# Expert weights in six pieces each, a new order of SyncE's requests, and a schedule searched again over wider drawings

## The chip, the cores and the metric

The kernel runs on one core of one Trainium2 chip. The metric is the device time of one execution in microseconds; lower is better. Before the change it is 1114.56 us, the median of three runs (1109.82 to 1116.76).

## What is computed

One decoder layer over `x` of 4 sequences x 512 tokens x 512 features, all in float32: attention with 64 compressed features, a selective scan over the 512 steps (512 channels x 16 states, gated by the layer-normed `x`), and a feed-forward block with a shared expert and 32 routed experts. The last block, cut to its core:

```python
topk_idx, topk_w = _gate(x, gate_w, gate_bias)          # 4 of 32 experts for each of the 2048 tokens
# _moe: the tokens of expert e stand in a buffer of CAP = 128 rows
buf = jnp.zeros((E, CAP, H)).at[flat_e, slot].set(x_rep, mode='drop')
h = silu(einsum('ech,ehf->ecf', buf, w1)) * einsum('ech,ehf->ecf', buf, w3)
ob = einsum('ecf,efh->ech', h, w2)                       # then back to the tokens, weighted, and summed
shared = silu(x @ shared_gate) * (x @ shared_up) @ shared_down
return out + shared
```

## The kernel before

**Two stages.** In the first (to about 868 us) the kernel works through the four sequences ("batches" b = 0 to 3). The recurrence is a hardware scan along time: for each batch 64 steps, each one state of 128 channels, go over the engines (decay on ScalarE, line 1112; input on GpSimd, line 868; the scan on VectorE, line 1442, and times C, line 1451; sums on TensorE, line 1683). Attention, norms, the router and the shared expert of the batches are fitted in between. The second stage is the loop over the 32 experts.

**Order of the first stage.** Every piece of work is a job (task, batch, index). `needs()` lists what each must wait for, `COST` gives its time on its engine, `LANDS` what a DMA takes beyond that, and `place()` puts the jobs one after the other on each engine. `schedule()` tries several rankings, among them some made from costs that are stretched by random factors, and keeps the order with the earliest planned end. The order says only in which sequence each engine does its jobs; at run time they wait for semaphores.

**The end of the first stage.** For batch 3: `y_gate` (line 1306) ends the scan's gating; then come layer norm, transposes (line 1546), the router's `logits` (TensorE, line 1625), `route` on VectorE (lines 1329 to 1388, with `chosen` at line 1370), `earlier` (TensorE, lines 1635 to 1638, counts the tokens that come before), `slots` (VectorE, to line 1416), and 16 `scatter` DMAs by GpSimd (line 856), which write the token rows into the DRAM buffer `rows_dram`. Beside them TensorE makes the shared expert: `ffn_gate` and `ffn_up` (line 1650) for 4 column blocks f and `ffn_down` (line 1663) for 4 token tiles. Each is cut into two halves of 2 matmuls of 128x512, which stand as 4 in the trace, since a float32 matmul takes two passes. `ffn_add` is line 1434. Column block f needs `shared` piece f (line 718), the down product two `down` pieces (line 725). There are two buffers, so `shared` 2 may only be asked for when `ffn_up` 0 is done, and the first piece of a batch when `ffn_down` of the batch before is done.

**SyncE** asks for all plain DMAs, in one queue, and stands still at each request until its semaphore is reached. Expert weights are 12 KB for each of 128 partitions (1.5 MB an expert), in 13 buffers that overlay the scan's tiles. So the first ten may be asked for after `y_gate` of batch 3 (`early`: 6 at once, `early_rest`: 4 later), three more after the last `ffn_down` (`late`), and the other 19 one by one as experts are done. `store` (line 729) writes the finished tokens to `out`.

**The expert loop.** For expert e TensorE turns the rows (line 1708), makes gate and up (line 1718), turns the hidden values (line 1735) and makes the down product (line 1745). VectorE copies it into one of four buffers (line 1470), and GpSimd adds it to `out` by an indirect DMA (line 883). The add of expert e waits for that of e-1, and the first one waits until all stores have landed. VectorE's copy of the token numbers (line 1483) waits for the add of four experts before. After each down product SyncE asks for the rows of expert e+4 (line 756) and the weights of e+13 (line 507).

## Time and profile before

| | us |
|---|---|
| median of the runs | 1114.56 |
| profiled execution, device time | 1114.55 |
| its span from first to last instruction | 1112.8 |

| engine | busy us | share of the span |
|---|---|---|
| TensorE | 876.7 | 79% |
| VectorE | 793.1 | 71% |
| GpSimd | 553.6 | 50% |
| ScalarE | 479.8 | 43% |

| last part of the chain that ended last | share of the span |
|---|---|
| the adds of the experts (DMA, line 883) | 17% |
| loads of shared weights (DMA, line 718) | 2% |
| stores of the tokens (DMA, line 729) | 1% |
| scatter of the rows (DMA, line 856) | 1% |

Over the span the DMA engines move 109.82 MB. A busy share is a mean over stages: the chain that ended last tells which work each stage waited for.

### The profile page before, as it was taken

Reading aid. Unit: us, or ns where it says so; the run is one execution under the profiler, and the core shown is the slowest. Engines: PE = TensorE matmul, PEld = TensorE weight load, DVE = VectorE, ACT = ScalarE, POOL = GpSimd, SP = SyncE. Lnnn points to the kernel's source line nnn. Section 1 sums busy time; section 2 is a strip of 40 time slices with the busy share of each in tenths; the row PEclk is TensorE's granted clock in tenths of the full one; section 3 lists DMA queues with packets and bytes.
Section 4 is the critical chain, followed back from the end, with each engine's and each line's share of the span. In section 5 each row is a group of like instructions: output and inputs, shape, how many; then the busy total and the mean of one; then the engine's idle time right before and its main releaser. Section 6 shows DMA issues by size and latency. Waiting matters only on the chain. (4 is left out here: it accounts for less than half of the span.)

```text
span 1112.8 us, 11552 instructions
## 1 busy us (share of the span) xinstructions
PE 876.7 (79%) x3258; PEld 491.7 (44%) x3258; DVE 793.1 (71%) x1425; ACT 479.8 (43%) x869; POOL 553.6 (50%) x507
## 2 busy tenths in 40 slices
PE   4676778587998887679869889978859698888991
PEld 1145433364554444555434556444524344333440
DVE  5489898999789999997999899999541122222330
ACT  2674485648654537376437664643200111111220
POOL 5485454865336898653448886367305012221222
PEclk8666688757679998666869996979879899999996
DMA  6440000000001222000001111001646998897542
GB/s 242 181 179 19 19 20 20 0 1 1 1 0 39 77 85 103 22 1 1 20 0 48 54 61 48 20 19 42 277 161 234 345 338 275 270 293 221 97 76 38
DMA packets 35711, 109.82 MB, mean 99 GB/s; under 512 B 7200, under 2 KB 7904, under 8 KB 31552
## 3 DMA queue, kind: packets, MB, share of 16 engines
q1 hardware_dynamic: 25920, 97.71, 24.2%
q0 software_dynamic: 9728, 11.37, 5.9%
q8 instruction: 27, 0.44, 0.2%
q14 instruction: 36, 0.29, 0.1%
HBM read 84.59 MB, written 38.80 MB: 111 GB/s over the span
## 5 line engine op out<-in xcount | busy, mean ns | idle before, releaser
L868 POOL TENSOR_TENSOR ex_w<-ex_w 128x512 f32<-128x512 f32 x256 | 332.9, 1316 | 221.8 <-DVE ex_w L1442 210.3
L1442 DVE TENSOR_TENSOR_SCAN ex_w<-bank,ex_w 128x512 f32<-128x512 f32 x256 | 303.0, 1207 | 3.1 <-POOL ex_w L868 1.2
L1112 ACT ACTIVATE bank<-ex_w,a_neg 128x512 f32<-128x512 f32 x256 | 175.3, 688 | 192.0 <-DVE ex_w L1442 188.3
L1683 PE MATMUL bank<-cf,ex_w 128*128 128x128 f32 x1024 | 188.4, 318 | 3.4 <-DVE ex_w L1451 3.4
L1674 PE MATMUL bank<-late,cb 96*128 96x512 bf16 x256 | 117.5, 462 | 78.2 <-DVE ex_w L1451 78.0
L1683 PEld LDWEIGHTS bank<-cf,ex_w 128*128 128x128 f32 x1024 | 154.5, 167 | 52.6 <-issue 34.2
L1451 DVE TENSOR_TENSOR ex_w<-ex_w,bank 128x512 f32<-128x512 f32 x256 | 164.6, 671 | 8.9 <-PE bank L1683 5.1
L883 POOL DMA_INDIRECT out<-base,ex_token x32 | 49.4, 1545 | 199.0 <-DVE ex_token L1483 143.3
L1650 PE MATMUL bank<-ex_w 128*128 128x512 f32 x256 | 127.2, 632 | 21.6 <-DMA ex_w<-shared_w 14.3
L1718 PE MATMUL bank<-ex_w,late 128*128 128x512 f32 x256 | 126.3, 618 | 1.5 <-ACT late L1127 1.5
L1483 DVE CAST ex_token<-late 128x1 uint32<-128x1 f32 x32 | 4.9, 152 | 130.9 <-DMA out<-base,ex_token 130.9
L856 POOL DMA_INDIRECT rows_dram<-ex_w,slot_i x64 | 64.2, 1003 | 67.7 <-DVE slot_i L1416 52.5
L1674 PEld LDWEIGHTS bank<-late,cb 96*128 96x128 bf16 x256 | 27.8, 109 | 128.0 <-DVE ex_w L1451 115.3
L1650 PEld LDWEIGHTS bank<-ex_w 128*128 128x128 f32 x256 | 48.8, 201 | 73.6 <-issue 61.6
L1718 PEld LDWEIGHTS bank<-ex_w,late 128*128 128x128 f32 x256 | 47.8, 197 | 49.9 <-issue 49.9
L1140 ACT COPY late<-bank 128x256 f32<-128x256 f32 x32 | 11.9, 373 | 119.2 <-PE bank L1735 119.2
L1663 PE MATMUL bank<-ex_w 128*128 128x512 f32 x128 | 60.4, 609 | 2.5 <-issue 1.6
L1745 PE MATMUL bank<-ex_w,late 128*128 128x512 f32 x128 | 60.3, 594 | 0.5 <-ACT late L1140 0.5
L1546 PE MATMUL bank<-cf,ex_w 128*128 128x128 f32 x232 | 42.2, 314 | 19.1 <-ACT ex_w L922 8.7
L1175 DVE SCALAR_TENSOR_TENSOR ex_w<-late,chn_w,ex_w 128x512 f32<-128x512 f32 x48 | 46.0, 958 | 6.8 <-ACT ex_w L932 6.0
L1546 PEld LDWEIGHTS bank<-cf,ex_w 128*128 128x128 f32 x232 | 30.8, 160 | 38.3 <-issue 19.5
L1524 PE MATMUL bank<-ex_w 128*128 128x512 f32 x64 | 34.0, 665 | 10.0 <-DMA cb<-const_b 6.9
(175 smaller groups left out, 1209.2 us busy)
## 6 DMA issues: line engine op xcount, KB each, us to landing
ex_w<-expert_w SPq DMA_DIRECT2D x32, 1536.0 KB, 8.5
ex_w<-shared_w SPq DMA_DIRECT2D x24, 512.0 KB, 3.9
rows_dram<-ex_w SPq DMA_DIRECT2D x1, 8448.0 KB, 25.1
late<-rows_dram SPq DMA_DIRECT2D x32, 264.0 KB, 3.2
base<-x_in SPq DMA_DIRECT2D x4, 1024.0 KB, 6.9
ex_w<-x_in SPq DMA_DIRECT2D x16, 256.0 KB, 2.7
out<-base SPq DMA_DIRECT2D x16, 256.0 KB, 3.0
ex_w<-ctx_t SPq DMA_DIRECT2D x4, 512.0 KB, 3.9
```

Of the source, the lines that this page charges most:

```text
L856: nc.gpsimd.indirect_dma_start(out=rows_dram, out_offset=bass.IndirectOffsetOnAxis(ap=slot_i[:, j:j + 1], axis=0), in_=rowx[:, j // TOPK, ...
L868: nc.gpsimd.tensor_tensor(scan_in[:, k % N_DBU, :], dtu[:, c, :], b_all[:, n, :], ALU.mult).then_inc(S["scan_in"], 1)
L1112: nc.scalar.activation(decay_ps[k % N_DA][:, :], dt_of(b, c), ACT.Exp, scale=a_neg[:, c, n:n + 1]).then_inc(S["decay"], 1)
L1442: V.tensor_tensor_scan(state[:, k % N_H, :], decay_ps[k % N_DA][:, :], scan_in[:, k % N_DBU, :], 0.0, ALU.mult, ALU.add).then_inc(S["scan" ...
L1451: V.tensor_tensor(state_c[:, k % N_HC, :], state[:, k % N_H, :], cb_ps[k % N_CB][:, :], ALU.mult).then_inc(S["times_c"], 1)
L1546: last = nc.tensor.transpose(ps[:, k * P:(k + 1) * P], src(k), ident)
L1650: last = MM(ps[:, :], shw[:, f % 2, which, k * P:(k + 1) * P], xT[:, k, :], start=(k == 0), stop=(k == KD - 1))
L1663: last = MM(ps[:, :], hT[:, f, t * P:(t + 1) * P], sh_down[:, f * D:(f + 1) * D], start=(f == 0), stop=(f == KF - 1))
L1674: MM(cb_ps[k % N_CB][:, :], pick[:, NS + n:NS + n + 1].to_broadcast([96, P]), bc_parts[:, b % 2, :], start=True, stop=True).then_inc(S["c_ ...
L1683: ins = MM(y_ps[:, t * P:(t + 1) * P], src[:, t * P:(t + 1) * P], ident, start=first and t == 0, stop=last and t == TT - 1, is_transpose=True)
L1718: last = MM(hid_ps[e % N_X][:, :], rowsT[:, e % N_X, k * P:(k + 1) * P], ex_w[:, e % N_W, k * F2:(k + 1) * F2], start=(k == 0), stop=(k == ...
L1745: last = MM(down_ps[e % N_X][:, :], hT_e[:, e % N_X, k * P:(k + 1) * P], ex_w[:, e % N_W, KD * F2 + k * D:KD * F2 + (k + 1) * D], start=(k ...
```

## The change

Four things change.

1. `load_expert` asks for the 12 KB of a partition in six DMAs of 2 KB a partition (256 KB each) instead of one of 1.5 MB. TensorE waits for the sum of all six.
2. `early` and `early_rest` become ten jobs, one for each expert. Their `needs` put experts 0 and 1 ahead of the first shared weights of batch 3, 2 to 5 behind them, and 6 to 9 between the later ones.
3. `needs` puts the stores of batch 3 behind the first four loads of rows, and `late` behind the stores.
4. `schedule()` runs 16 rounds instead of 6 and stretches costs by 0.7 to 1.3 instead of 0.85 to 1.15, from another seed. So the order of the first stage changes on all engines.

```diff
-JUSTIFIED, ROUNDS = 8, 6
+JUSTIFIED, ROUNDS = 8, 16
...
-        "store": [("ffn_add", b, i)],
+        "store": [("ffn_add", b, i)] + ([("rows", b, N_R - 1)] if b == B - 1 else []),
...
-        "early": [("y_gate", B - 1, CH - 1)], "early_rest": [("early", B - 1, 0), ("down", B - 1, 1)],
+        "early": [("y_gate", B - 1, CH - 1)] + [("shared", B - 1, 1), ("shared", B - 1, 2), ("shared", B - 1, 3), ("down", B - 1, 0), ("down", B - 1, 1)][:max(0, i - N_EARLY + 2) if i >= N_EARLY else int(i >= 2)],
...
-        "late": [("ffn_down", B - 1, TT - 1), ("rows", B - 1, N_R - 1)],
+        "late": [("ffn_down", B - 1, TT - 1), ("rows", B - 1, N_R - 1), ("store", B - 1, TT - 1)],
...
-            STRETCH[task] = draw.uniform(0.85, 1.15)
+            STRETCH[task] = draw.uniform(0.7, 1.3)
...
         def load_expert(sp, e, j):
-            sp.dma_start(ex_w[:, j, :], expert_w[bass.ts(e, P), :]).then_inc(w_in[j], 16)
+            for i in range(PIECES):
+                part = slice(i * WCOLS // PIECES, (i + 1) * WCOLS // PIECES)
+                sp.dma_start(ex_w[:, j, part], expert_w[bass.ts(e, P), part]).then_inc(w_in[j], 16)
...
-                        pe.wait_ge(w_in[e % N_W], 16 * (e // N_W + 1))
+                        pe.wait_ge(w_in[e % N_W], 16 * PIECES * (e // N_W + 1))
```

SyncE's requests around the end of the first stage, before (`expert_w` are expert weights, `shared_w` the shared expert's, `out<-base` stores, `late<-rows_dram` rows of experts; the first row here is `store` 0 of batch 2):

```order
L729 DMA out<-base 128x512
L507 DMA ex_w<-expert_w 128x3072 x6
L729 DMA out<-base 128x512 x2
L718 DMA ex_w<-shared_w 128x1024 x2
L729 DMA out<-base 128x512
L718 DMA ex_w<-shared_w 128x1024 x2
L725 DMA ex_w<-shared_w 128x1024 x2
L507 DMA ex_w<-expert_w 128x3072 x4
L756 DMA late<-rows_dram 128x528
L729 DMA out<-base 128x512
L756 DMA late<-rows_dram 128x528 x3
L729 DMA out<-base 128x512 x2
```

In the kernel before, three experts (line 507, x3) and then the last store follow on this. The same place after the change (six pieces make an expert; lines 510, 721, 728, 732 and 755 answer to 507, 718, 725, 729 and 756):

```order
L732 DMA out<-base 128x512 x2
L510 DMA ex_w<-expert_w 128x512 x12
L721 DMA ex_w<-shared_w 128x1024 x2
L732 DMA out<-base 128x512 x2
L510 DMA ex_w<-expert_w 128x512 x24
L721 DMA ex_w<-shared_w 128x1024
L510 DMA ex_w<-expert_w 128x512 x6
L721 DMA ex_w<-shared_w 128x1024
```

Only two experts now stand ahead of the first shared weights of batch 3, and four more behind them. Further down, one expert stands between each two of the remaining shared pieces; then come the four loads of rows, all four stores, and the three experts of `late` as the last.

TensorE at the end of batch 3's scan, before (1663 is `ffn_down` of batch 2, 1546 x4 a turn of the gate, 1546 x16 the turns of the normed tokens, 1625 `logits`, 1650 gate and up of the shared expert of batch 3, 1635 the start of `earlier`, 1683 state sums):

```order
L1546 MATMUL bank<-cf,ex_w 128x128 x4
L1683 MATMUL bank<-cf,ex_w 128x128 x4
L1663 MATMUL bank<-ex_w 128x512 x2
L1546 MATMUL bank<-cf,ex_w 128x128 x4
L1663 MATMUL bank<-ex_w 128x512 x10
L1546 MATMUL bank<-cf,ex_w 128x128 x16
L1625 MATMUL bank<-gw,ex_w 128x32 x16
L1650 MATMUL bank<-ex_w 128x512 x12
L1635 MATMUL bank<-chosen,cb 128x32
```

And after the change (each line number is one less):

```order
L1545 MATMUL bank<-cf,ex_w 128x128 x4
L1682 MATMUL bank<-cf,ex_w 128x128 x4
L1662 MATMUL bank<-ex_w 128x512 x2
L1545 MATMUL bank<-cf,ex_w 128x128 x4
L1662 MATMUL bank<-ex_w 128x512 x4
L1545 MATMUL bank<-cf,ex_w 128x128 x16
L1649 MATMUL bank<-ex_w 128x512 x2
L1624 MATMUL bank<-gw,ex_w 128x32 x16
L1649 MATMUL bank<-ex_w 128x512 x10
L1634 MATMUL bank<-chosen,cb 128x32
```

After the last turn of the gate, batch 2's down product has 4 matmuls left instead of 10; the first half of the shared expert's gate now stands ahead of `logits`, with its wait for shared weights.

## Rows read from the trace of the kernel before

**Rows 1.** Windows of all engines: us, each engine's busy us, clock, DMA share, GB/s

```profile
0.00:787.00 787.00, 620.97 (x2505) 369.44 (x2506) 705.79 (x1132) 429.32 (x760) 486.29 (x455) 0.79 0.14 47
889.00:1024.00 135.00, 115.16 (x333) 53.49 (x331) 34.53 (x111) 24.81 (x56) 26.38 (x18) 0.96 0.89 289
1024.00:1112.70 88.70, 64.40 (x196) 30.92 (x196) 22.17 (x69) 14.56 (x33) 23.06 (x15) 0.89 0.41 69
```

**Rows 2.** Chain that ended last, 787 to 890: start us, us, what

```profile
787.02 8.60 PE bank L1663 x20
795.64 22.25 DMA ex_w<-shared_w
818.03 12.00 PE bank L1650 x24
...
854.71 13.00 DMA rows_dram<-ex_w,slot_i
...
873.63 14.49 DMA out<-base
...
889.02 6.54 DMA out<-base,ex_token
```

**Rows 3.** Timeline, start us, us, engine, line, instruction, of the last batch's router and first expert

```profile
798.52 5.24 PE L1625 MATMUL bank<-gw,ex_w 128*128 128x32 f32 x32 [0.88 <-ACT ex_w L1037]
...
811.14 1.02 DVE L1370 TENSOR_REDUCE chosen<-hot 128x128 bf16<-128x512 f32 x1
...
829.85 0.18 PE L1635 MATMUL bank<-chosen,cb 128*128 128x32 bf16 x1
...
862.52 0.69 DVE L1434 TENSOR_TENSOR base<-base,bank 128x512 f32<-128x512 f32 x1 [1.03 <-PE bank L1663]
...
885.02 0.69 DVE L1470 COPY base<-bank 128x512 f32<-128x512 f32 x1 [0.80 <-PE bank L1745]
```

**Rows 4.** Timeline of SyncE's DMA queue, start us, us, what is asked for

```profile
787.86 3.10 SPq L507 DMA_DIRECT2D ex_w<-expert_w  x6
...
896.63 0.32 SPq L756 DMA_DIRECT2D late<-rows_dram  x1
...
902.44 0.32 SPq L756 DMA_DIRECT2D late<-rows_dram  x1
...
931.59 0.43 SPq L507 DMA_DIRECT2D ex_w<-expert_w  x1
...
939.59 0.43 SPq L507 DMA_DIRECT2D ex_w<-expert_w  x1
```

**Rows 5.** Chain that ended last, expert stage: issue of an add, us until it landed

```profile
934.67 5.05 DMA out<-base,ex_token
...
940.58 7.12 DMA out<-base,ex_token
...
1023.90 4.34 DMA out<-base,ex_token
...
1102.56 1.54 POOL out L883
```

**Rows 6.** Line 883, landing times of the adds, 889 to 1024, then 1028 to 1112

```profile
DMA to landing us min/median/max: 4.3/6.8/11.2
...
DMA to landing us min/median/max: 4.4/4.6/5.0
```

**Rows 7.** DMA of 0 to 10 us, of 43.5 to 68 and of 889 to 1024; GB/s in 40 slices

```profile
GB/s 0 0 0 0 0 0 16 164 98 115 246 393 410 410 410 426 393 426 398 340 331 361 376 355 219 235 212 147 295 295 344 276 415 313 341 224 281 195 231 266
...
GB/s 298 412 403 417 400 417 393 386 390 390 386 383 386 386 386 390 386 389 376 390 393 393 386 390 386 386 390 390 386 390 386 390 386 386 386 386 386 385 458 361
...
q0 software_dynamic: 2448, 4.46, 19.9%
```

**Rows 8.** DMA issues: what, count, KB each, median us to landing

```profile
ex_w<-x_in SPq DMA_DIRECT2D x16, 256.0 KB, 2.7
...
rows_dram<-ex_w,slot_i POOLq DMA_INDIRECT x64, 2.4
```

More of the change, by code:

```diff
@@ L48 @@
 N_EARLY, N_GATED, N_FFN = 6, 10, 12
+PIECES = 6
 F2 = 2 * FE
@@ L91 @@
              "scatter": 1.35, "scan_in": 1.42},
-    "sp": {"ctx": 0.5, "tile": 0.5, "shared": 0.5, "down": 0.5, "store": 0.5, "batch": 0.5, "blank": 1.0, "early": 3.0,
-           "early_rest": 2.0, "rows": 0.5, "late": 1.5},
+    "sp": {"ctx": 0.5, "tile": 0.5, "shared": 0.5, "down": 0.5, "store": 0.5, "batch": 0.5, "blank": 1.0, "early": 0.5,
+           "rows": 0.5, "late": 1.5},
 }
@@ L97 @@
 LANDS = {"ctx": 5.0, "tile": 2.8, "shared": 4.5, "down": 4.5, "store": 3.0, "batch": 5.5, "blank": 28.0, "scatter": 3.0,
-         "early": 0.0, "early_rest": 0.0, "rows": 3.0, "late": 0.0}
+         "early": 0.0, "rows": 3.0, "late": 0.0}
 HANDOFF, OWN = 0.2, 0.06
@@ L230, in jobs @@
                      down=2, store=TT, batch=1)
-    once = {"weff": 0, "wout": 0, "weff_copy": 0, "wout_copy": 0, "lat_sum": 0, "blank": 0, "early": B - 1, "early_rest": B - 1, "late": B - 1}
+    once = {"weff": 0, "wout": 0, "weff_copy": 0, "wout_copy": 0, "lat_sum": 0, "blank": 0, "late": B - 1}
     every = [(task, b, i) for task, n in per_batch.items() for b in range(B) for i in range(n)]
-    every = [j for j in every if j[0] not in once and j[1] in ONLY.get(j[0], range(B))] + [(task, b, 0) for task, b in once.items()] + [("rows", B - 1, i) for i in range(N_R)]
+    every = [j for j in every if j[0] not in once and j[1] in ONLY.get(j[0], range(B))] + [(task, b, 0) for task, b in once.items()] + [("rows", B - 1, i) for i in range(N_R)] + [("early", B - 1, i) for i in range(N_GATED)]
     known = set(every)
@@ L334, in schedule @@
     found = justified(place(after, then, None), JUSTIFIED)
-    draw = np.random.default_rng(1)
+    draw = np.random.default_rng(2)
     for _ in range(ROUNDS):
         for task in ENGINE:
-            STRETCH[task] = draw.uniform(0.85, 1.15)
+            STRETCH[task] = draw.uniform(0.7, 1.3)
         ranks = [latest_starts(after, then, {j: e - LANDS.get(j[0], 0.0) for j, e in t[3].items()})
@@ L737, in blank, with early @@
                     sp.dma_start(out[B * T:B * T + P, :], rowx[:, 1, 0:D]).then_inc(rows_zeroed, 16)
-                def early(b, i):
-                    sp.wait_ge(*done("y_gate", B - 1, CH - 1))
-                    for e in range(N_EARLY):
-                        load_expert(sp, e, e)
-                def early_rest(b, i):
-                    for e in range(N_EARLY, N_GATED):
-                        load_expert(sp, e, e)
+                def early(b, e):
+                    if e == 0:
+                        sp.wait_ge(*done("y_gate", B - 1, CH - 1))
+                    load_expert(sp, e, e)
                 def load_rows(b, e):
@@ L764, in _ @@
                 tasks = dict(rows=load_rows, late=late_experts, ctx=load_ctx, tile=load_tile, shared=load_shared, down=load_down, store=store, batch=load_batch,
-                             blank=blank, early=early, early_rest=early_rest)
+                             blank=blank, early=early)
                 for task, b, i in ORDER["sp"]:
```

## The prediction

> **What bounds the kernel now.** I read the chain that ended last first, since it shows what each stage waited for, then windows of the engines, then the DMA queues.
>
> Three stretches stand out. To 787 us VectorE is busy for 705.79 of 787 us, with DMA at 0.14 [rows 1]: the scan is bound there by VectorE, and the transfers do not matter. From 787 to 889 the chain goes mostly through DMAs [rows 2]. The shared weights of batch 3 are asked for at 795.64 and land 22.25 us later, behind six experts that were asked for at 787.86 [rows 4]. The last scatter takes 13.00 us to land, while all scatters have a median of 2.4 [rows 8]. The last store takes 14.49 us, and the first add waits for it until 889.02. From 889 on the chain is the adds: issue, landing, issue.
>
> The expert loop has two paces. TensorE's own is 5.81 us an expert: SyncE asks for rows after each down product, at 896.63 and 902.44 [rows 4]. The adds are slower. The 18 issued from 889.02 to 1023.90 are 17 periods of (1023.90 - 889.02)/17 = 7.93 us, the 14 from there to 1102.56 take (1102.56 - 1023.90)/14 = 5.62 [rows 2, 5]. The first 18 land in 6.8 us (median, up to 11.2), the last 14 in 4.6 [rows 6]. The first have weights beside them (DMA share 0.89), the last do not (0.41) [rows 1].
>
> **What delays an add.** One issued at 934.67 lands after 5.05 us, the next, at 940.58, after 7.12 [rows 5]. The weights before the first were asked for at 931.59, 3 us earlier; before the second at 939.59, 1 us earlier [rows 4]. So an add finds the 12 KB rows of an expert ahead of it and waits for what is left. Each of the 16 DMA engines has 8 such rows.
>
> **Six pieces.** What 2 KB rows cost: the blank rows of 2112 B move at about 389 GB/s, for 24 us [rows 7]. So one row of 2048 B takes 2048 x 16/389 = 84 ns of an engine, and eight of them, one DMA's share, 0.67 us. How many rows stand ahead of an add is not shown for small ones; I bound it. If the engine fetches a fixed number of rows or one DMA's share, an add waits 0.67 us at most, and 0.67 more if each of its own 8 rows alternates with one of the other queue. It then lands in 4.6 + 1.34 = 5.9 us, in 4.6 when it finds the queue idle. If it fetches by bytes, nothing is gained. An add is issued 0.86 us after the one before has landed (934.67 + 5.05 = 939.72, next at 940.58 [rows 5]). So the period lies between TensorE's 5.81 and 0.86 + 5.9 = 6.8. DMA work agrees with that: per expert 1.57 MB of weights and 0.27 of rows at 389 GB/s are 4.7 us, the add 0.199 x 135/17 = 1.6 us [rows 1, 7], together 6.3. As up to 13 experts are loaded ahead, this need not bind, but the engines are hardly ever idle. I take 6.5. Gain: 17 x (7.93 - 6.5) = **24.3 us**. Ends: 17 x (7.93 - 5.81) = 36 and 0. The 14 unloaded periods stay at 5.62.
>
> The Trainium skill has a rule on this turn-taking: an engine goes round its queues and drains one packet of descriptors, typically 9 to 17, before it changes (DMA: Bandwidth & Descriptors, section "Queues, rings and completion order"). A fixed number is the favourable case above. By the page's 17 rows, at the 84 ns worked out here, an add would wait 1.4 us once and the period would be 0.86 + 4.6 + 1.4 = 6.9; the sum below would then be 1073, inside the forecast's own range. No row here shows the number.
>
> SyncE needs 3.10 us for six requests [rows 4], 0.52 each, so 3.1 us an expert, under the 5.81 of the loop. A piece of 256 KB in 0.52 us is more than the 389 GB/s that the engines take, so requests don't starve them.
>
> **The end of the first stage**, step by step, if the scan ends when it does now:
> - `y_gate` is done at 787.86. The new order has one more `ffn_add` (0.69 [rows 3]) ahead of it: 788.5. Experts 0 and 1 are 3.15 MB, 8.1 us at 389 GB/s, from about 790 to 798.1; shared piece 0 (0.52 MB) follows in 1.3 us and lands at about 800.3.
> - TensorE has two halves of `ffn_down` left instead of five, so it no longer holds up the request. A half is 8.60/5 = 1.72 us [rows 2]. `logits` could start at 798.52 as now [rows 3], but the first half of `ffn_gate` stands ahead of it and waits until 800.3: `logits` ends at 800.3 + 1.9 + 5.24 = 807.4, 3.7 later than now (803.76).
> - `chosen` ended 8.4 us after `logits` (812.16 [rows 3]), so 815.8. TensorE has five halves to do meanwhile, to 816.5; then `earlier` runs, at 816.5 instead of 829.85: **-13.3**. The scatters follow in step: the last one is issued at 854.71 - 13.3 = 841.4 [rows 2].
> - Experts 2 to 5 (16.2 us) run from 802 to 818, so shared piece 2 lands at about 820.5, when block 1 is done on TensorE (816.5 + 2 x 1.72 = 819.9). From there one expert (4.0 us) stands ahead of each piece, and a block takes 4 x 1.72 = 6.9 us, so the pieces are in time. Block 3 ends at 834.5, and eight halves of `ffn_down` at 834.5 + 0.9 + 13.8 = 849.2, instead of 862.52.
> - The last expert of `early` is through at about 840, so the last scatter lands in 3 us, at 844.4 instead of 867.71. The first rows land at 847.7, before TensorE is free. It starts the experts at 849.4.
> - From the landing of the scatters (867.71) to the first copy (885.02) it takes 17.3 us now, about 3 of them for the rows (a load of 256 KB has 2.7 [rows 8]). So the first copy comes at 849.4 + 14.3 = 863.7. The stores are ahead of `late` and land at about 853. The first add is issued at 863.7 + 0.8 = 864.5: **-24.5**. What is late next is TensorE, no longer a DMA.
>
> **The new search.** It reorders the scan stage. VectorE's work stays; it is idle for 787 - 705.79 = 81 us there, part of it the start. I take 0, with 9 us to either side, a ninth of that idle time.
>
> **The sum**, against the profiled execution, 1114.55 (the median of the runs is 1114.56): 1114.55 - 24.5 - 24.3 = 1065.7, **1066 us**. Its floor by TensorE's pace: 864.5 + 31 x 5.81 + (1112.70 - 1102.56) + 1.8 = 1056.6.
>
> **Rivals.**
> - A, the pieces don't relieve the adds: an engine fetches by bytes, or has as much of the small rows ahead as of the large. For it: each expert still brings 4 us of transfers in each period, in one queue. Against: the adds land in 5.05 when little is left. 1066 + 24.3 = 1090.
> - B, the gate in front of `logits`: if shared piece 0 lands late, router, scatters and rows all wait. Each us behind 800.3 costs one; at 825 the whole 24.5 is gone: 1066 + 24.5 = 1090. For it: a load behind weights took 22.25 us before. Against: that was behind six experts, not two.
> - C, the other side: small DMAs run one after another instead of overlapping. One of 256 KB lands 2.7 us after its request [rows 8]; six in a row are 16.2 us an expert, 19 of them 308 us, and the kernel would end near 864.5 + 308 = 1172 or later. It decides against the change from 6.5 + 48.8/17 = 9.4 us an expert. Against: the kernel begins with 14 loads of at most 512 KB each, and while they run the engines reach 410 to 426 GB/s [rows 7].
> - D, the scan stage gets so much slower by the new order that it eats the gain: it needs 38 us or more, nearly half of the idle time again. Nothing in the rows speaks for it. 1104 or more.
>
> For C the Trainium skill has a rule that speaks against the change: batch transfers to at least 1 MiB (DMA: Bandwidth & Descriptors, section "Bandwidth"), with about 2.0 us + bytes/436 GB/s for one DMA. Taken one after another that is 2.6 us a piece and 15.6 an expert, an estimate from that page. The first 10 us of this trace show overlap instead.
>
> **How the numbers follow.** My forecast 0.62, with its own range 1050 to 1078 (TensorE's floor or periods of 7.2, and the scan); A 0.18, B 0.1, C 0.03, D 0.03, and 0.04 for a gain that goes past the forecast's range. Low 1047 (the floor less 9), high 1094 (A or B with part of the other). About 1% can be told from no change. Faster by more than 1% (below 1103.4): 0.94; within: 0.02 (part of D); slower: 0.04.
>
> **What would show it.** Right: shared weights of batch 3 land near 800, `earlier` near 816, the first add near 864, landings of loaded adds with a median under 6 us, periods of 6.5. Wrong: landings still of 7 to 8 us (A); TensorE idle ahead of the shared gate for more than 3 us (B); TensorE waiting for expert weights (C); `y_gate` of batch 3 far from 788 (D).

## The result, and the profile of the changed kernel

| | median us | range | runs |
|---|---|---|---|
| before | 1114.51 | 1106.29 to 1127.54 | 20 |
| after | 1105.05 | 1096.01 to 1113.7 | 20 |

The ratio of after to before is 0.9924, with a 95% interval of 0.9901 to 0.9946. The change gains about 9 us, not 48: the prediction of 1066 us (1047 to 1094) is wrong by 39. It had given 0.02 to a time within 1% of the kernel before, which is where the interval lies. The profiled execution of the changed kernel took 1096.01 us, the shortest of the 20. So its profile can explain 30 of the 39; the other 9 are a spread between executions, which is treated with the experiments.

Windows of all engines in the changed kernel, with the columns of [rows 1]: the first stage, the 17 periods of adds with weights beside them, and the rest.

```profile
0.00:792.30 792.30, 612.69 (x2520) 361.82 (x2521) 718.69 (x1135) 427.01 (x760) 486.14 (x455) 0.81 0.14 47
873.68:1005.66 131.98, 113.00 (x342) 52.72 (x340) 34.68 (x110) 25.47 (x57) 26.36 (x18) 1.00 0.99 308
1005.66:1094.20 88.54, 64.24 (x196) 30.90 (x196) 22.52 (x69) 14.53 (x33) 23.22 (x15) 0.88 0.40 70
```

The loaded periods last (1005.66 - 873.68)/17 = 7.76 us; they were 7.93 [rows 2, 5]. The DMA share rose from 0.89 [rows 1] to 0.99, the rate only from 289 to 308 GB/s: the share counts the time of packets under way, and small rows raise it more than they raise the rate. The 14 unloaded periods take (1083.9 - 1005.66)/14 = 5.59, as before.

Landing times of the adds (line 882) in the second of these windows, which answers to the first line of [rows 6]:

```profile
DMA to landing us min/median/max: 5.5/7.0/7.8
```

The longest landings (11.2 us) are gone, and so are those near 4.3; the median did not fall from its 6.8. In the third window the landings are what they were.

The chain that ended last in the changed kernel, 798 to 890 us, as [rows 2]:

```profile
798.17 7.68 DMA ex_w<-shared_w
805.99 3.75 PE bank L1649 x4
809.74 3.65 PE bank L1624 x32
...
820.77 1.06 DVE chosen L1369
...
825.82 19.14 PE bank L1649 x40
...
845.85 13.97 PE bank L1662 x32
...
873.68 7.65 DMA out<-base,ex_token
...
882.21 6.90 DMA out<-base,ex_token
```

The three long DMAs of [rows 2] (22.25, 13.00, 14.49) are gone; one of 7.68 is left, and then TensorE's work is the path. That part of the mechanism is as predicted: the last scatter is issued at 850.38 and lands in about 3 us. From the first request for experts to the first add it takes 873.68 - 791.94 = 81.7 us; before it was 889.02 - 787.86 = 101.2 [rows 2, 4].

The timeline around it (SPq is SyncE's queue; in brackets what ended the engine's wait, and its length):

```profile
791.94 6.18 SPq L510 DMA_DIRECT2D ex_w<-expert_w  x12
...
798.17 1.15 SPq L721 DMA_DIRECT2D ex_w<-shared_w  x2
...
800.53 14.59 SPq L510 DMA_DIRECT2D ex_w<-expert_w  x24
...
805.99 3.75 PE L1649 MATMUL bank<-ex_w 128*128 128x512 f32 x4 [3.73 <-DMA ex_w<-shared_w]
```

TensorE waits 3.73 us for the shared weights, with the router's `logits` behind them. Later it waits once more, ahead of `earlier` (line 1634), for VectorE's `ffn_silu` (line 1420), which stands behind `route` there:

```profile
825.10 0.19 PE L1634 MATMUL bank<-chosen,cb 128*128 128x32 bf16 x1 [1.37 <-DVE ex_w L1420]
```
A request costs SyncE 6.18/12 = 0.52 us, and 14.59/24 = 0.61 in the longer row.

### The profile page after: what moved, and what is told of

The parts are those of the page before. It is cut to its first block and busy times, and to the rows that moved or that the text cites. A ratio compares the mean times of both kernels' runs of the same rounds, so it can differ in the third digit from the quotient of the medians.

```text
span 1094.2 us, 11712 instructions
## 1 busy us (share of the span) xinstructions
PE 859.4 (79%) x3258; PEld 478.7 (44%) x3258; DVE 804.7 (74%) x1425; ACT 477.5 (44%) x869; POOL 553.1 (51%) x507
## 5 line engine op out<-in xcount | busy, mean ns | idle before, releaser
L1682 PE MATMUL bank<-cf,ex_w 128*128 128x128 f32 x1024 | 189.3, 319 | 2.4 <-DVE ex_w L1450 2.3
L1673 PE MATMUL bank<-late,cb 96*128 96x512 bf16 x256 | 114.6, 454 | 86.2 <-DVE ex_w L1450 85.0
L1682 PEld LDWEIGHTS bank<-cf,ex_w 128*128 128x128 f32 x1024 | 154.6, 167 | 50.1 <-issue 30.3
L1649 PE MATMUL bank<-ex_w 128*128 128x512 f32 x256 | 130.6, 647 | 6.1 <-DMA ex_w<-shared_w 3.7
L1717 PE MATMUL bank<-ex_w,late 128*128 128x512 f32 x256 | 120.3, 593 | 1.5 <-ACT late L1126 1.5
L1545 PE MATMUL bank<-cf,ex_w 128*128 128x128 f32 x232 | 46.0, 332 | 32.7 <-ACT ex_w L921 13.3
L1662 PE MATMUL bank<-ex_w 128*128 128x512 f32 x128 | 60.8, 612 | 1.6 <-DVE ex_w L1429 1.6
L1744 PE MATMUL bank<-ex_w,late 128*128 128x512 f32 x128 | 60.3, 594 | 0.5 <-ACT late L1139 0.5
L1545 PEld LDWEIGHTS bank<-cf,ex_w 128*128 128x128 f32 x232 | 32.9, 170 | 53.0 <-issue 30.4
L1174 DVE SCALAR_TENSOR_TENSOR ex_w<-late,chn_w,ex_w 128x512 f32<-128x512 f32 x48 | 48.8, 1016 | 6.9 <-ACT ex_w L931 6.0
L1523 PE MATMUL bank<-ex_w 128*128 128x512 f32 x64 | 33.4, 670 | 11.8 <-DMA cb<-const_b 6.9
```

Of the source, the lines that this page charges most:

```text
L1545: last = nc.tensor.transpose(ps[:, k * P:(k + 1) * P], src(k), ident)
L1649: last = MM(ps[:, :], shw[:, f % 2, which, k * P:(k + 1) * P], xT[:, k, :], start=(k == 0), stop=(k == KD - 1))
L1662: last = MM(ps[:, :], hT[:, f, t * P:(t + 1) * P], sh_down[:, f * D:(f + 1) * D], start=(f == 0), stop=(f == KF - 1))
L1673: MM(cb_ps[k % N_CB][:, :], pick[:, NS + n:NS + n + 1].to_broadcast([96, P]), bc_parts[:, b % 2, :], start=True, stop=True).then_inc(S["c_ ...
L1682: ins = MM(y_ps[:, t * P:(t + 1) * P], src[:, t * P:(t + 1) * P], ident, start=first and t == 0, stop=last and t == TT - 1, is_transpose=True)
L1717: last = MM(hid_ps[e % N_X][:, :], rowsT[:, e % N_X, k * P:(k + 1) * P], ex_w[:, e % N_W, k * F2:(k + 1) * F2], start=(k == 0), stop=(k == ...
```

## The experiments

"Expected" quotes what stood on record before each run. "Loop" is the time from the first add to the last, read from each trace: 213.5 us before [rows 2, 5] and 210.2 after. "Front" is the time from the first request for experts to the first add: 101.2 and 81.7. A time from one execution has no interval. Each kernel has one profile, so loop and front are numbers of one execution: the changed kernel's loop, traced three times with its weights and turns unchanged, came out at 210.2, 213.2 and 212.4 us (the third is the run with `logits` first), and differences of 3 us or less in the loop are not read as effects.

### Which part of the change does what

**The changed kernel once more**, unchanged.

> The changed kernel once more, for its stages in a second profile. In the first profile of the changed kernel batch 3's y_gate ended at 792, the first add was issued at 874 and 17 loaded periods took 7.76 us; that execution took 1096 us, while the median of the runs is 1105. Theory 1, the scan stage varies from run to run: y_gate is some us away from 792 here, the loaded periods stay within 0.1 of 7.76, and the time moves with y_gate. Theory 2, the expert loop varies: y_gate stays within 1 us and the periods move by 0.3 or more.

Measured: 1106.93 us, ratio to before 0.9896 (0.9819 to 0.9973); the profiled execution took 1104.84. Front 80.2, loop 213.2. So this is the changed kernel at its usual time. Against the 1096.01 of the first profile, the first request for experts comes 7.5 us later (799.4 instead of 791.9), the loop is 3.0 longer and the front 1.5 shorter. The loaded periods are 7.87 us.

**The changed kernel with whole experts:** all of the change but the pieces.

```diff
-PIECES = 6
+PIECES = 1
```

> The changed kernel with each expert in one DMA of 12 KB a partition, all orders as they are. Theory 1, the pieces give nothing: the loaded stretch is bound by the DMA engines (share 0.99 with pieces), so the 17 loaded periods stay at 7.7 to 8.0 us with long and short landings in turn as before the change, and the time is within 5 us of the changed kernel's. Theory 2, the pieces relieve the adds but their gain is lost elsewhere: periods of 8.3 us or more here, 10 us or more slower than the changed kernel.

Measured: 1109.62 us, ratio 0.9933 (0.9897 to 0.9969), beside 0.9924 (0.9901 to 0.9946) with the pieces. Loop 214.4 against 210.2 and 213.2, loaded periods 7.97 against 7.76 and 7.87. The pieces change nothing that can be measured in the time. In the loaded periods whole experts stand at a DMA share of 0.90 and move 297 GB/s, the pieces (in the repetition) at 0.99 and 304: the share of 0.99 belongs to the small rows and is not what sets the pace.

**The kernel before with six pieces:** the pieces alone.

```diff
+PIECES = 6
-            sp.dma_start(ex_w[:, j, :], expert_w[bass.ts(e, P), :]).then_inc(w_in[j], 16)
+            for i in range(PIECES):
+                part = slice(i * WCOLS // PIECES, (i + 1) * WCOLS // PIECES)
+                sp.dma_start(ex_w[:, j, part], expert_w[bass.ts(e, P), part]).then_inc(w_in[j], 16)
...
-                        pe.wait_ge(w_in[e % N_W], 16 * (e // N_W + 1))
+                        pe.wait_ge(w_in[e % N_W], 16 * PIECES * (e // N_W + 1))
```

> The kernel before with six pieces an expert and nothing else. Theory 1 (pieces give nothing): loaded periods of 7.7 to 8.0 us instead of 7.93, a time within 5 us of the kernel before. Theory 2 (pieces relieve the adds): periods of 7.4 or less, 8 us or more faster. A third outcome, slower by 5 us or more, would mean that small rows make the shared weights and the last store, which stand behind six and three experts here, land later: each expert then takes 4.8 us instead of 3.7.

Measured: 1114.6 us, ratio 0.9988 (0.9951 to 1.0025). Loaded periods 7.72 instead of 7.93, loop 209.9. By the interval the pieces gain 5.5 us at most and may lose 3; the 24 us that the prediction put on them are ruled out. This is rival A.

**The kernel before with the new order of SyncE's requests:** whole experts, and all other engines in the old order.

```diff
+at_ = ORDER["sp"].index(("early", B - 1, 0))
+ORDER["sp"] = ORDER["sp"][:at_] + [
+    ("early", 3, 0), ("early", 3, 1), ("store", 2, 1), ("store", 2, 2), ("shared", 3, 0), ("shared", 3, 1), ("store", 2, 3),
...
+    ("rows", 3, 0), ("rows", 3, 1), ("rows", 3, 2), ("rows", 3, 3),
+    ("store", 3, 0), ("store", 3, 1), ("store", 3, 2), ("store", 3, 3), ("late", 3, 0)]
...
```

> The kernel before, with SyncE's requests from the first expert on in the new order (two experts ahead of batch 3's first shared weights, the stores ahead of the last three experts), weights in one DMA each, and every other engine in its old order. Theory 1 (the front gain is the order of requests alone): shared weights land near 803 instead of 817.9, the first add is issued 15 to 25 us earlier than 889, loaded periods stay at 7.9, time 12 to 25 us faster than before. Theory 2 (the front gain needs the searched order on TensorE): under 5 us faster.

Measured: 1086.58 us, ratio 0.9739 (0.9674 to 0.9805). Taken once more it had 1090.36 and 0.9807 (0.976 to 0.9854); that run stands below. So the order of requests alone gains 24 to 29 us by the medians, more than the whole change. Its chain, in the stretch that the change is about:

```profile
799.86 5.23 PE bank L1628 x32
805.09 8.79 PE bank L1653 x16
813.90 8.54 DMA ex_w<-shared_w
822.57 13.99 PE bank L1653 x32
837.44 13.97 PE bank L1666 x32
...
865.27 6.94 DMA out<-base,ex_token
```

`logits` (L1628) runs at 799.86 and waits for no weights. One long wait for shared weights is left (8.54 us). `earlier` starts at 817.14 where the prediction had 816.5 for the changed kernel, the last scatter is issued at 842.11 for 841.4, and the first add at 865.27 for 864.5. Front 76.1, loop 211.1.

**New requests and six pieces**, the other engines in the old order: the two edits above together.

> The old orders with the new requests (1086.6 us with one DMA an expert) and six pieces an expert. Theory 1, pieces give next to nothing: loaded periods of 7.6 to 7.8 us against 7.77, time within 3 us of 1086.6. Theory 2, they help the adds once the order is good: periods under 7.4, 1080 or less.

Measured: 1093.8 us, ratio 0.9832 (0.9785 to 0.9879). Front 77.1, loop 212.1. Beside whole experts (0.9739 and 0.9807) the pieces again gain nothing; whether they lose a few us is not settled, since the intervals overlap. Against the changed kernel (1105.05), which has the same requests and pieces, it is 11 us faster: that is what the new orders of the other engines cost, together with SyncE's new order ahead of the first expert, which this edit leaves old as well. The two ratios' intervals do not touch.

**The changed kernel with the old search** (rounds, seed and stretch as before, requests and pieces new).

```diff
-JUSTIFIED, ROUNDS = 8, 16
+JUSTIFIED, ROUNDS = 8, 6
-    draw = np.random.default_rng(2)
+    draw = np.random.default_rng(1)
-            STRETCH[task] = draw.uniform(0.7, 1.3)
+            STRETCH[task] = draw.uniform(0.85, 1.15)
```

> The changed kernel with the old search (6 rounds, stretches of 0.85 to 1.15, the old seed) over the new needs; the order it finds is neither that of before nor the changed kernel's. Theory 1, the changed kernel's own order is a poor one in batch 3's scan (it crowds TensorE between 700 and 740 us): y_gate here is back at 787 to 791 with little spread and the kernel takes 1086 to 1092. Theory 2, the new needs themselves cost the scan stage, whatever the search: y_gate at 792 or later again, 1095 or more.

Measured: 1096.2 us (1085.56 to 1101.87), ratio 0.9756 (0.9698 to 0.9814). The wider search lost against the old one on the chip; by how much is loose, since the medians alone give 1096.2/1114.83 = 0.983 and the runs spread over 16 us. This order too has half of `ffn_gate` ahead of `logits`, and its front is long, 80.9 us.

**The changed kernel with `logits` first:** one swap in TensorE's order.

```diff
+at_ = ORDER["pe"].index(("logits", B - 1, 0))
+ORDER["pe"][at_ - 1], ORDER["pe"][at_] = ORDER["pe"][at_], ORDER["pe"][at_ - 1]
```

> The changed kernel with logits of batch 3 ahead of the first half of the shared expert's gate on TensorE, as in the kernel before. Theory 1: from y_gate to the first add it takes 80 to 82 us in the changed kernel and 76.1 with the old TensorE order and the new requests, and the gate in front of logits is that difference: 76 to 78 here, 3 to 6 us faster than the changed kernel (1099 to 1103). Theory 2, the difference comes from the first matmuls on a slow clock or elsewhere: under 2 us.

Measured: 1097.45 us, ratio 0.9845 (0.9798 to 0.9892). Front 76.8, against 81.7 and 80.2 with the gate first and 76.1 to 77.1 in the old orders. So the half of the gate ahead of `logits` costs 3 to 5 us of front. This is rival B, at a fifth of its price or less. The run is 7.6 us under the changed kernel; what goes beyond the front is within its interval.

### The part of the loss that lies in the scan stage

What is left of the 11 us is in the first stage. The first request for experts comes at 787.9 before, at 789.2 with the new requests and at 791.3 with the pieces too; over all twelve profiles of the old orders, those further down included, it lies between 781.9 and 797.6, in nine of them between 787.5 and 790.3. In the changed kernel's orders it comes at 791.9 (its first profile), 799.4 (again), 801.9 (whole experts), 803.0 (`logits` first) and 792.0 (the last kernel below). A third to a half of what these executions lose against the first arises near 690 to 740 us. The window 690 to 740 of the changed kernel, of its repetition, of the new orders with whole experts, and of the new requests in the old orders:

```profile
690.00:740.00 50.00, 45.28 (x181) 25.02 (x180) 44.27 (x125) 23.51 (x53) 23.64 (x22) 0.90 0.08 23
```
```profile
690.00:740.00 50.00, 49.38 (x191) 27.30 (x189) 42.27 (x125) 23.61 (x54) 21.77 (x21) 0.80 0.10 33
```
```profile
690.00:740.00 50.00, 49.45 (x173) 26.78 (x173) 39.50 (x122) 22.44 (x51) 19.34 (x19) 0.73 0.08 24
```
```profile
690.00:740.00 50.00, 41.81 (x181) 22.85 (x180) 46.74 (x126) 26.96 (x58) 24.98 (x22) 0.91 0.08 22
```

The first number after the length is TensorE's busy time; the clock is third from the end. The same number of matmuls (181) takes TensorE 45.28 us in the new order and 41.81 in the old one, at the same clock. At a granted clock of 0.80 or 0.73 TensorE is busy for 49.4 of 50 us, and VectorE, which bounds this stage, falls from 44.27 to 42.27 and 39.50 busy. Scan steps 225 to 232 of the 256 then take 48.6 and 51.4 us instead of 46.4; in the old order they take 34.3 in nine profiles, and 39.2, 42.1 and 42.2 in the other three. Of the 12 us that the new order needs more here at the same clock it has made up 8 by the end of the scan. So the new order crowds TensorE there, and a lower clock costs time in an order that had more room before. The clock differs from execution to execution of one kernel. That it makes the 9 us between the profile and the median is argued from these profiles, not shown by a run that changes the clock alone; and the old order was slow there too once, at 0.75 with 46.38 busy (the run with four pieces a turn).

### Why the loaded periods stayed

**No late weights.** New requests and pieces, and the 19 experts that are loaded inside the loop not loaded. TensorE uses whatever the buffers hold.

```diff
                     load_rows(B, e)
-                    if e - N_R + N_W < E:
-                        load_expert(sp, e - N_R + N_W, (e - N_R) % N_W)
...
-                        pe.wait_ge(w_in[e % N_W], 16 * PIECES * (e // N_W + 1))
+                        pe.wait_ge(w_in[e % N_W], 16 * PIECES)
```

> Old orders, new requests, six pieces, but the 19 late experts are not loaded: experts 13 to 31 use the weights that lie in their buffers, so this part of the result is another one. Theory 1, the adds are late only because of weight traffic beside them: apart from the first two or three adds (the last three early experts are still on their way) all periods are at TensorE's 5.8 us, first add to last 180 to 183 us instead of 212. Theory 2, something else in the first half of the loop slows them (rows, the SyncE queue): the first 17 periods stay at 6.5 us or more.

Measured: 1052.6 us in its one execution. All 31 periods of the loop in one window, and the landings in it:

```profile
860.70:1040.50 179.80, 174.34 (x538) 84.86 (x536) 58.56 (x178) 40.00 (x90) 47.90 (x31) 0.99 0.54 92
```
```profile
DMA to landing us min/median/max: 4.4/4.8/5.0
```

A period is 179.8/31 = 5.80, and TensorE is busy for 174.34 of the 179.8 us: this is its own pace, the 5.81 that the prediction used. So late weights do cost the adds 212.1 - 179.8 = 32 us. The cause was right, and the remedy failed. (The time as a whole is lower by more, since the first request came at 781.9 in this execution.)

**Half of each late row**, in six pieces each half as wide: as many rows as with 2 KB, half of the bytes. The other half of each late expert is missing.

```diff
-            part = slice(i * WCOLS // PIECES, (i + 1) * WCOLS // PIECES)
+            part = slice(i * WCOLS // PIECES, (i + 1) * WCOLS // PIECES - (WCOLS // PIECES // 2 if e >= N_W else 0))
```

> Old orders, new requests, six pieces, but of the 19 late experts each piece moves only the first 1 KB of its 2 KB a partition (the other half of their weights isn't loaded, so their results are other ones). As many rows, half the bytes. Theory 1, an add is late in proportion to the bytes beside it: with 7.82 us loaded and 5.62 unloaded, periods of 6.4 to 6.8. Theory 2, a fixed number of rows or requests goes first: periods of 7.3 or more.

Measured: 1068.51 us in its one execution. Loop 189.9, loaded periods 6.43. The excess over 179.8 is 10.0 us, a third of what all bytes cost, with the same number of rows. Alone this does not tell bytes from a fixed number of rows ahead of an add: rows half as large take less time too. The next run does.

**Twelve pieces of 1 KB a partition.**

```diff
-PIECES = 6
+PIECES = 12
```

> Old orders, new requests, 12 pieces of 1 KB a partition: the same bytes, twice the rows and requests. Theory 1 (bytes): loaded periods of 7.6 to 8.1, as with 6 pieces (7.82) and with 1 (7.77). Theory 2 (a fixed number of rows goes first, what the prediction rested on): the wait per add halves again, periods of 7.2 or less. A third outcome, above 8.5: SyncE, at 0.5 us a request 6 us an expert, becomes the bound.

Measured: 1100.27 us in its one execution. The periods fall to 7.31 and the loop to 207.0, but the front grows from 77 to 90.5 us: SyncE's requests take twice as long there, 24 in 12.24 us for the first two experts. With all bytes in rows of 1 KB the loop gains 5 us of 32. Against the run before, the rows are as large and twice as many, and the excess is 27 us instead of 10. If an add waited for a fixed number of rows, these two would be alike, and both would have half the excess of rows of 2 KB. So the excess goes with the bytes and little with the size of the rows. One thing besides differs: SyncE asks almost without a break here (the first six of its turns in the loop take 6.2 to 7.5 us each), so that the stream is also more even.

**A steadier stream:** new requests, six pieces, and four of them in each turn of the loop instead of six in each of the first 19.

```diff
+                left = [(e, i) for e in range(N_W, E) for i in range(PIECES)]
                 for e in range(N_R, E):
                     load_rows(B, e)
-                    if e - N_R + N_W < E:
-                        load_expert(sp, e - N_R + N_W, (e - N_R) % N_W)
+                    turn = A_TURN if e < E - 1 else len(left)
+                    while left and turn and left[0][0] - N_W <= e - N_R:
+                        load_piece(sp, left[0][0], left[0][0] % N_W, left[0][1])
+                        left.pop(0)
+                        turn -= 1
...
```

> As the last one, but after each down product SyncE asks for 4 pieces (1 MB) of the next experts' weights instead of 6, so that the 19 late experts are spread over 28 turns instead of 19. Theory 1, the loaded stretch is bound by DMA work (share 0.99 over 17 periods in the changed kernel; 19 experts of 4.8 us, rows and adds fill it): with 4/6 of the weights in a turn the work is 3.2 + 0.7 + 1.5 = 5.4 us, and the periods fall to 5.9 to 6.4 for some 28 adds; first add to last 31 x 6.1 = 189 us instead of 211, time about 1066. Theory 2, an add is late by a fixed wait whenever weights are in flight: periods of 7 or more over all 28, 1090 or slower.

Measured: 1089.5 us, ratio 0.9779 (0.9733 to 0.9825). Periods 6.84 in the first 17 and 6.51 in the last 14, since the weights now spread over 25 of them. Loop 207.4: the spreading moves the cost and takes off 5 us. Both are missed, the 5.9 to 6.4 of the first theory and the 7 of the second.

**The same in three pieces of 4 KB, two a turn** (`PIECES = 3`, `A_TURN = 2`).

> Old orders, new requests, three pieces of 4 KB a partition, two of them (1 MB) in a turn, so the late weights are spread over 28 turns as in the run with four of six pieces (1089.5 us; first add to last 207.4). Theory 1 (bytes beside an add set its delay, the size of rows doesn't matter): first add to last 204 to 209 us; time 1082 to 1091 by where the scan stage ends. Theory 2 (larger rows cost the adds more): 211 or more.

Measured: 1085.21 us, ratio 0.9751 (0.9718 to 0.9784). Loop 208.0. The size of the pieces makes no difference again.

**The same, asked for later in the turn.** So far SyncE asked for weights as soon as a down product was done. Here it waits until TensorE has turned the next expert's rows.

```diff
                 for e in range(N_R, E):
                     load_rows(B, e)
+                    sp.wait_ge(turned, e)
```

> The kernel before with the new requests of SyncE, late weights in three pieces of 4 KB a partition, two pieces a turn, as in the run with two of three a turn, and one thing more: SyncE asks for them a step later in each turn, once TensorE has turned the rows of the expert that the turn is for, and not as soon as the buffer is free. In the run with two of three a turn the request stood some 1.6 us ahead of the issue of an addition and both moved data at once; loaded periods were 6.96 us, and in the kernel without late weights 5.80. Theory one, the two collide in time and a shift into the gap between two additions relieves them: loaded periods of 5.8 to 6.2, first addition to last 181 to 190 us (208.0 with two of three a turn), 1060 to 1070 us. Theory two, it is the bytes beside the additions and not their place in the turn: periods stay at 6.4 to 7.0, first to last 205 to 211, 1082 to 1090 us.

Measured: 1073.99 us, ratio 0.9638 (0.9577 to 0.97). Loop 198.4. Requests and adds of two turns, first as soon as the buffer is free (the kernel with two of three a turn), then later:

```profile
938.48 0.92 SPq L521 DMA_DIRECT2D ex_w<-expert_w  x2
946.01 0.91 SPq L521 DMA_DIRECT2D ex_w<-expert_w  x2
```
```profile
941.08 1.54 POOL L898 DMA_INDIRECT out<-base,ex_token  x1 [6.41 <-DVE ex_token L1498]
946.85 1.54 POOL L898 DMA_INDIRECT out<-base,ex_token  x1 [4.22 <-DVE ex_token L1498]
```
```profile
935.75 0.83 SPq L521 DMA_DIRECT2D ex_w<-expert_w  x2
941.56 0.82 SPq L521 DMA_DIRECT2D ex_w<-expert_w  x2
```
```profile
934.02 1.54 POOL L899 DMA_INDIRECT out<-base,ex_token  x1 [4.43 <-DVE ex_token L1499]
939.97 1.54 POOL L899 DMA_INDIRECT out<-base,ex_token  x1 [4.41 <-DVE ex_token L1499]
```

In these two turns a request stood 0.8 to 2.6 us ahead of an add's issue before; now it stands 1.6 to 1.7 us behind one, and the next add comes 4.2 us later. These turns are not all turns: the place drifts in both kernels. Over all requests of the loop the median distance behind the last add's issue falls from 4.9 to 2.8 us, and that ahead of the next one's grows from 3.0 to 3.8. By the packet times of the traces an undisturbed add moves its data from 2.1 to 4.3 us after its issue. In just that stretch, after each of the first 25 issues, the plain queue moves 0.33 MB on average with the early request and 0.23 with the later one, and with the early one it is often nothing at one add and 0.6 MB at the next. So the later request takes weights out of the way of the adds' data, and not all of them. The windows of the first 25 periods, in the same order:

```profile
864.30:1037.00 172.70, 160.11 (x486) 76.40 (x484) 50.09 (x158) 36.26 (x81) 38.60 (x25) 0.99 0.88 249
```
```profile
863.60:1027.00 163.40, 158.35 (x487) 75.68 (x485) 50.72 (x158) 36.20 (x81) 38.62 (x26) 1.00 0.92 262
```

The rate rises from 249 to 262 GB/s in 9.3 us less: 43.0 and 42.8 MB, the same transfers. The median landing falls from 5.9 to 5.4 us. Neither expectation is met (181 to 190 us by the collision, 205 to 211 by the bytes): where the request stands in the turn is worth 9.6 us of the loop (11 us of the time), and 18.6 of the excess stay.

**A whole expert a turn, later** (`A_TURN = 3`), and **the new requests again**, as the base of these runs.

> The same with all three pieces of an expert in its turn, so that only the moment of the request differs from the new requests alone (and the piece size, which changed little). Theory one, collision: loaded periods of 5.9 to 6.8 instead of 7.77, first addition to last 183 to 196 us instead of 211.1, 1062 to 1076 us. Theory two, the bytes: periods of 7.6 to 7.9, 209 to 213 us, 1085 to 1092 us.

> The kernel before with the new requests of SyncE alone, once more, as the base of the three others on this chip: 1084 to 1091 us, loaded periods 7.7 to 7.9, first addition to last 209 to 213 us. It also tells again whether the largest single effect, 26 to 28 us by the order of the requests alone, holds.

Measured: 1081.97 us, ratio 0.9733 (0.9684 to 0.9783), loop 204.1; the base 1090.36, 0.9807 (0.976 to 0.9854), loop 210.6, periods 7.78. With nothing changed but the moment and the three pieces, 6.6 us of the loop go, which lies between the two theories (183 to 196 us and 209 to 213). The windows of the loaded periods, base first:

```profile
863.40:995.60 132.20, 116.28 (x342) 54.83 (x340) 34.61 (x110) 25.47 (x57) 26.27 (x17) 0.96 0.93 301
```
```profile
865.90:996.70 130.80, 118.22 (x360) 55.58 (x358) 36.38 (x116) 26.81 (x60) 27.80 (x18) 1.00 0.98 312
```

18 periods fit into 130.8 us where 17 took 132.2. By an estimate, a whole expert (1.57 MB at 389 GB/s, 4.0 us) does not fit into the gap between two adds' data (5.8 - 2.2 = 3.6 us); two thirds of one (2.7 us) do. In the stretch from 2.1 to 4.3 us after an issue the plain queue moves 0.53 MB on average in the base and 0.42 with the later request, over 17 adds.

**The changed kernel with the same loop** (three pieces, two a turn, later).

> The changed kernel with three pieces instead of six, two of them a turn, asked for later in the turn as in the run before this. If what the loop of the experts gains is its own, and the new orders of the engines lose elsewhere, it differs from the changed kernel (1105) by what theory one or two gives there: 1080 to 1088 us by the collision, 1098 to 1106 by the bytes; and it stays some 12 to 20 us above the run without the new orders in both cases.

Measured: 1090.24 us, ratio 0.9815 (0.9753 to 0.9877). Loop 194.4, front 81.3. It is 15 us under the changed kernel and 16 above the same loop in the old orders (the four runs spread from 1079.68 to 1096.51, so both differences are loose by some us). With a loop of 194.4 against 198.4 the loss by the new orders lies outside the loop, and adds to it.

## Why the prediction was wrong

Against the profiled execution (1096.01, where the sum gave 1065.7) the miss of 30.3 us has two terms: 17 x (7.76 - 6.5) = 21.4 and 873.68 - 864.5 = 9.2. The unloaded periods give 0.4 back.

- **Six pieces, 24.3 us: wrong.** The step that failed is "if the engine fetches a fixed number of rows or one DMA's share, an add waits 0.67 us at most", and the choice of 6.5 near that end of the bounds. The ends, 36 and 0 us, held, and 0 within 5.5 was measured: late adds follow the bytes beside them, and the size of the rows takes 5 us of 32 at most. Two things were not seen. First, I called DMA work of 6.3 us an expert one that "need not bind". But TensorE runs ahead of the adds: in 132 us it does 342 of its 538 matmuls, 20 experts' worth, and asks for their rows and for weights at its own pace. In the window 308 GB/s x 132 us = 40.7 MB are moved; the adds are 4.5 of them, and the other 36 are 20 experts of 1.84 MB, where I had counted 17. By the prediction's own prices (4.7 us for an expert's transfers, 1.6 for an add) that is 20 x 4.7 + 17 x 1.6 = 121 of the 132 us, an estimate. With six pieces or none the loaded window moves 289 to 308 GB/s: the shorter landings of every second add had made up for the long ones, and the pieces only made them alike. Second, the place of the requests in the turn, which the pieces leave where it was. Why an add shares the engines with small rows no better than with large ones stays open.
- The Trainium skill's rule on turn-taking (DMA: Bandwidth & Descriptors, section "Queues, rings and completion order") with 17 rows of a queue gave 6.9 us for the period. The measured 7.76 with six pieces and 7.31 with twelve don't follow it, and neither do 7.31 and 6.43 us, measured with rows of one size, where only the second has half as many of them; the number of rows that stand ahead of an add is not settled by any run.
- **The end of the first stage, 24.5 us: right in mechanism, 9.2 too early in place.** `y_gate` came 3.4 us later than its 788.5; the shared piece 14 us after it, not 11.8; the half of the gate took 3.75 us, not 1.9; `logits` 3.65, not 5.24, and by luck these two misses cancel but for 0.3 us. Together `logits` ended at 813.4, 6.0 late. `chosen` followed after the 8.4 us that the prediction had. The five halves then took 10.5 us, not 9.1, and TensorE waited 1.4 more for `ffn_silu`, a wait that the prediction did not have; so `earlier` came 8.6 late. Where `logits` stands first and the orders are the old ones the step holds to 1 us in the one profile shown: 865.27 measured for 864.5.
- **The new search, 0 with 9 to either side: mis-sized.** It is 4 us at the request for the experts in the first profile, 11.6 in its repetition, and 11 us with the gate's place in the medians of runs that differ in the engines' orders alone (1105.05 against 1093.8). I took VectorE's idle time as the room and did not look at how full TensorE is in the new order.
- **Rivals.** A (0.18) is what happened to the pieces, though its 1090 us did not come alone. B (0.1) was there with 3 to 5 us instead of 25. C did not happen: the 192 pieces land in 5.2 us (median) while a request takes 0.52 to 0.61, so they overlap, and TensorE waits for no expert weights. The Trainium skill's rule of at least 1 MiB a transfer (DMA: Bandwidth & Descriptors, section "Bandwidth") is not borne out here: pieces of 256 KB cost nothing that a run shows, as long as they queue up; only with twelve pieces does the front grow, with SyncE's time for the requests. D in a small form. A with parts of B and D ends above 1094, which the range left out.

## What to carry to other kernels

Before cutting a large transfer to let small ones through, count the work of the DMA engines over the stretch with everything that runs ahead: where that fills most of the stretch, fewer bytes or another moment helped here and smaller transfers did not. Moving a request to the point of the turn at which the latency-bound transfer has just passed is a one-line edit (here 7 to 10 us of the loop). Test each part of a compound change alone: here the order of one queue gained 24 to 29 us, the pieces nothing, and the new orders of the other engines took 11 back; the parts that worked, with the later request, make 1073.99 us, 0.9638 of before (0.9577 to 0.97), the fastest of those that compute the whole layer. And where a planner orders engines, look at the busy share of each in every stretch: the new order has TensorE busy for 91% of one where the old one has 84%, and for 99% once the clock dips.

## What the runs showed of the hardware

- The late weights, 29.9 MB beside the adds, cost the loop 30.8 us as whole experts (210.6 against 179.8 us), 32.3 in pieces of 2 KB a partition and 27.2 in pieces of 1 KB; half of the bytes, in pieces of 1 KB, cost 10.0. By the last two the excess grows faster than the bytes.
- The busy share of the DMA engines is not their rate: in loaded periods whole experts stand at 0.90 with 297 GB/s, six pieces at 0.99 with 304 (both in the changed kernel's orders).
- TensorE's granted clock fell where `logits` runs: to 0.71 in the kernel before (798 to 804 us, after 11 us at 1.00 in which it was busy for 10.64), to 0.77 with the new requests alone (800 to 815), and in the changed kernel so:

```profile
792.00:806.00 14.00, 6.07 (x23) 3.08 (x21) 4.61 (x11) 4.94 (x8) 1.72 (x4) 0.77 0.93 327
806.00:814.00 8.00, 8.00 (x37) 5.52 (x38) 0.22 (x1) 0.28 (x1) 0.00 (x0) 0.71 1.06 399
...
806.00:809.74 3.74, 3.74 (x6) 1.67 (x6) 0.00 (x0) 0.00 (x0) 0.00 (x0) 0.50 1.06 405
809.74:813.39 3.65, 3.65 (x33) 3.65 (x33) 0.00 (x0) 0.00 (x0) 0.00 (x0) 0.97 1.05 395
...
846.00:860.00 14.00, 14.00 (x36) 6.30 (x36) 2.21 (x4) 0.00 (x0) 4.13 (x5) 1.00 0.83 269
```

  In the changed kernel TensorE was busy for 6.07 of the 14 us ahead of it, so the wait is not what all three have in common. A granted clock of 0.71 is a mean between 1.2 and 2.4 GHz: the four matmuls of half a gate run at 0.50, the lower level, and take 3.75 us, four of the down product 1.75 at 1.00 (13.97/8). So the gate's half did not only stand ahead of `logits`, it also took the low clock, and cost 3.75 us and not 1.9. `logits` behind it ran at 0.97 and took 3.65 us; at 0.71 it took 5.24 in the kernel before.
- A request of 256 KB takes SyncE 0.52 us (6.18/12) or 0.61 (14.59/24), and one of 128 KB 0.51 (12.24/24). Twelve pieces an expert are therefore 6 to 7 us of SyncE, more than TensorE's 5.81.
